# DLRM tower on one core: where the packed chunks and the weights are split, and the order of the last step

### Which function is being tuned?

```python
e = stack([tbl_f[ids[:, f]] for f in range(26)], axis=1)   # 2048 x 26 x 128
T = concatenate([r_dense[:, None, :], e], axis=1)          # 2048 x 27 x 128
Z = einsum('bnd,bmd->bnm', T, T)
z = Z[:, iu0, iu1]                                         # upper triangle, 351
h = concatenate([z, r_dense], axis=1)                      # 479
h = maximum(h @ W_top1 + b_top1, 0)                        # 512
h = maximum(h @ W_top2 + b_top2, 0)                        # 256
y = h @ W_top3                                             # 2048 x 1
```

### What does the change do?

The rest of a step begins with the first transposed chunk of the second tile. The packed chunks are split (`packed_high`, `packed_low`) after pair sets 2 and 3 of the first tile, where they were split just ahead of the first layer; writing `packed` again waits for the low part and not for the first layer's matmuls. The weights are loaded after the ids of step 1, and split during step 1 (high parts after the `rows0` chunks on ScalarE, low parts amid the pair copies on VectorE) where they were split in step 0. The last step has an order of its own: both tiles' pairs first, then the layers of the step before it. The first tables' low parts are made between the first one-hot pieces, and `row_base` is scaled by ScalarE from an integer iota.

```diff
-    REST = (("pairs0", 0), ("pairs0", 1), ("pairs0", 2), ("rows1", 0), ("pairs0", 3), ("pairs0", 4), ("pairs0", 5),
+    REST = (("rows1", 0), ("pairs0", 0), ("pairs0", 1), ("pairs0", 2), ("pairs0", 3), ("pairs0", 4), ("pairs0", 5),
             ("rows1", 1), ("pairs0", 6), ("pairs0", 7), ("mlp1", 0), ("rows1", 2), ("mlp1", 1), ("mlp1", 2),
             ("rows1", 3), ("mlp1", 3), ("mlp2", 0), ("rows1", 4), ("mlp3", 0)
             ) + tuple(("pairs1", u) for u in range(8))
+    LAST_REST = (("rows1", 0), ("pairs0", 0), ("pairs0", 1), ("pairs0", 2), ("pairs0", 3), ("rows1", 1), ("pairs0", 4),
+                 ("pairs0", 5), ("rows1", 2), ("pairs0", 6), ("pairs0", 7), ("rows1", 3), ("rows1", 4)
+                 ) + tuple(("pairs1", u) for u in range(8)
+                 ) + tuple(("mlp1", f) for f in range(4)) + (("mlp2", 0), ("mlp3", 0))
+    LOW_WEIGHTS_AFTER = {("rows1", 0): (0, 1), ("pairs0", 1): (2,), ("pairs0", 3): (3,), ("pairs0", 5): (4,)}
...
# SyncE
-                wait(sp, s_m1, KH1 * k)            (pack, last_pack; GpSimd's part too)
+                wait(sp, s_packed_lo, k)
...
+            load_ids(1, 0)
+            load_ids(1, 1)
+            load_ids(1, 2)
             for i in range(W1_PIECES):
                 sp.dma_start(w1_raw[:, i * W1_CHUNKS:(i + 1) * W1_CHUNKS],
...
-                if more:
+                if k and more:
                     load_ids(k + 1, 0)
...
# ScalarE
                     copy_chunk(k, kind, c)
+                    if k == 1 and kind == "rows0":
+                        split_high(NO + c)
...
                     elif kind == "pairs0" and n % 2 == 0:
                         copy_set(k, 0, n)
+                        if k and n == 2:
+                            packed_high(k - 1)
                     elif kind == "pairs1" and n % 2 == 0:
                         copy_set(k, 1, n)
-                        if n == 2:
+                        if n == 2 and k + 1 < STEPS:
                             dense_high(k)
                     elif kind == "mlp1":
-                        if n == 0:
-                            packed_high(k - 1)
                         mlp1(k - 1, n)
+                        if n == KH1 - 1 and k + 1 == STEPS:
+                            dense_high(k)
...
-                    if k == 0 and (kind, n) == ("pairs0", SETS - 1):
-                        for n in range(NO, N_SPLIT):
-                            split_high(n)
...
# VectorE
             for q in range(AHEAD):
                 onehot_piece(0, q)
+                if q % 2:
+                    split_low(q // 2)
...
                         copy_set(k, 0, n)
+                        if k and n == 3:
+                            packed_low(k - 1)
...
-                        if n == 0:
-                            packed_low(k - 1)
                         mlp1(k - 1, n)
...
+                    if k == 1 and (kind, n) in LOW_WEIGHTS_AFTER:
+                        for w in LOW_WEIGHTS_AFTER[(kind, n)]:
+                            split_low(NO + w)
```

More of the change, by code:

```diff
@@ L79, in bass_dlrm_tower @@
             ) + tuple(("pairs1", u) for u in range(8))
+    LAST_REST = (("rows1", 0), ("pairs0", 0), ("pairs0", 1), ("pairs0", 2), ("pairs0", 3), ("rows1", 1), ("pairs0", 4),
+                 ("pairs0", 5), ("rows1", 2), ("pairs0", 6), ("pairs0", 7), ("rows1", 3), ("rows1", 4)
+                 ) + tuple(("pairs1", u) for u in range(8)
+                 ) + tuple(("mlp1", f) for f in range(4)) + (("mlp2", 0), ("mlp3", 0))
+    assert sorted(REST) == sorted(LAST_REST)
     OFFSETS_AFTER = (("pairs0", 6), ("pairs1", 4), ("pairs1", 6))
+    LOW_WEIGHTS_AFTER = {("rows1", 0): (0, 1), ("pairs0", 1): (2,), ("pairs0", 3): (3,), ("pairs0", 5): (4,)}
     LAYERS = ("mlp1", "mlp2", "mlp3")
     def rest_of_step(k):
-        return tuple((kind, n) for kind, n in REST if k or kind not in LAYERS)
+        return tuple((kind, n) for kind, n in (LAST_REST if k == STEPS - 1 else REST) if k or kind not in LAYERS)
     def chunk_order(k):
@@ L155, in bass_dlrm_tower @@
         ident = sb("ident", [P, P], F32)
+        first_row = sb("first_row", [P, 1], I32)
         row_base = sb("row_base", [P, 1], F32)
@@ L196, in bass_dlrm_tower @@
         s_ident = sem("ident_ready")
+        s_first_row = sem("first_row_ready")
         s_row_base = sem("row_base_ready")
@@ L242, in bass_dlrm_tower @@
         N_SPLIT = len(splits)
+        assert N_SPLIT - NO == ROWS_CHUNKS
         y_dram = out.rearrange("(k b) o -> k o b", b=STEP)
@@ L321, in pack @@
                 sp.wait_ge(s_products, 16 * QUAD * (k + 1))
-                wait(sp, s_m1, KH1 * k)
+                wait(sp, s_packed_lo, k)
                 if k == 0:
@@ L336, in last_pack @@
                 sp.wait_ge(s_products_pool, 16 * (QUAD // 2))
-                sp.wait_ge(s_m1, KH1 * k)
+                sp.wait_ge(s_packed_lo, k)
                 for g in range(0, GROUPS, 2):
@@ L371, in _ @@
                     pack(k - 1)
-                if more:
+                if k and more:
                     load_ids(k + 1, 1)
                     load_ids(k + 1, 2)
+                if more:
                     load_dense(k + 1, 0)
@@ L388, in _ @@
                                     pattern=[[-1, P]], channel_multiplier=1).then_inc(s_ident, 1)
-            nc.gpsimd.iota(row_base[:], pattern=[[0, 1]], base=0, channel_multiplier=-ROWS_PER_PART,
-                           allow_small_or_imprecise_dtypes=True).then_inc(s_row_base, 1)
+            nc.gpsimd.iota(first_row[:], pattern=[[0, 1]], base=0, channel_multiplier=ROWS_PER_PART).then_inc(s_first_row, 1)
             pool.wait_ge(s_idx_first, 16)
@@ L415, in _ @@
             pool.wait_ge(s_products_pool, 16 * (QUAD // 2))
-            pool.wait_ge(s_m1, KH1 * k)
+            pool.wait_ge(s_packed_lo, k)
             for g in range(1, GROUPS, 2):
@@ L622, in _ @@
                 if k == 0:
+                    act.wait_ge(s_first_row, 1)
+                    nc.scalar.activation(row_base[:], first_row[:], ACT.Copy, scale=-1.0).then_inc(s_row_base, 1)
                     act.wait_ge(s_row_base, 1)
@@ L713, in _ @@
                 onehot_piece(0, q)
+                if q % 2:
+                    split_low(q // 2)
             for k in range(STEPS):
-                if k == 0:
-                    split_low(0)
-                    split_low(1)
                 for q in range(AHEAD, PIECES):
@@ L727, in _ @@
                         copy_set(k, 0, n)
+                        if k and n == 3:
+                            packed_low(k - 1)
                     elif kind == "pairs1" and n % 2:
                         copy_set(k, 1, n)
-                        if n == 3:
+                        if n == 3 and k + 1 < STEPS:
                             dense_low(k)
@@ L734, in _ @@
                     elif kind == "mlp1":
-                        if n == 0:
-                            packed_low(k - 1)
                         mlp1(k - 1, n)
+                        if n == KH1 - 1 and k + 1 == STEPS:
+                            dense_low(k)
                         if k + 1 < STEPS:
                             onehot_piece(k + 1, n)
-                    if k == 0 and (kind, n) == ("pairs0", SETS - 1):
-                        for n in range(NO, N_SPLIT):
-                            split_low(n)
+                    if k == 1 and (kind, n) in LOW_WEIGHTS_AFTER:
+                        for w in LOW_WEIGHTS_AFTER[(kind, n)]:
+                            split_low(NO + w)
             packed_low(STEPS - 1)
```

### Where does the old version spend its time?

The page is one execution under the profiler, slowest core; times in us unless marked ns, Lnnn a source line. Parts: engine busy times, 40 slices in busy tenths (PEclk is TensorE's granted clock), DMA queues, the critical chain, the costliest instruction groups (busy, mean ns, idle before and its releaser), DMA issues.

```text
span 436.2 us, 8138 instructions
## 1 busy us (share of the span) xinstructions
PE 365.2 (84%) x3072; PEld 350.5 (80%) x3072; DVE 236.6 (54%) x719; ACT 220.1 (50%) x311; POOL 274.9 (63%) x285
## 2 busy tenths in 40 slices
PE   0377829988999799988999899979999899989337
PEld 0477819987998799988998789978998799889336
DVE  0699346845576456834484456836583457542211
ACT  1456643555556465464546545564565555545113
POOL 6786778777757774777657773777577773710110
PEclk9999978999999999998999899999999899999858
DMA  4999561852259523851266223972287224300310
GB/s 121 236 253 242 101 132 47 154 140 76 56 111 149 101 62 82 148 126 50 56 120 161 74 56 88 135 122 54 69 156 137 54 56 97 83 20 2 63 36 0
DMA packets 47839, 43.91 MB, mean 101 GB/s; under 512 B 29306, under 2 KB 40604, under 8 KB 47802
## 3 DMA queue, kind: packets, MB, share of 16 engines
q1 hardware_dynamic: 38809, 25.04, 30.4%
q0 software_dynamic: 8992, 18.37, 16.7%
HBM read 37.84 MB, written 5.55 MB: 99 GB/s over the span
## 4 chain that ended last, share of the span: by engine, by line
PE 75%; DMA 9%; ACT 6%; SPq 3%; issue 3%; DVE 3%; POOL 1%; DVEq 0%; ACTq 0%
PE ps_vec L441 28%; PE ps_pair L474 21%; PE ps_vec L459 7%; PE ps_mlp L480 6%; PE ps_mlp L481 5%; PE ps_mlp L482 5%; DMA tab_lo_raw<-tbl 3%; DMA rows<-tbl,idx 3%; SPq L306 2%; ACT vecs L576 2%; PE ps_mlp L527 2%; DVE packed_lo L697 2%; DMA products<-prods 2%; ACT ids_bc L566 1%; ACT feat_hi L592 1%
## 5 line engine op out<-in xcount | busy, mean ns | idle before, releaser
L403 POOL DMA_INDIRECT rows<-tbl,idx x272 | 270.3, 994 | 111.9 <-issue 73.7
L441 PE MATMUL ps_vec<-onehot,tab_hi 125*128 125x256 f32 x576 | 145.7, 292 | 22.7 <-DVE tab_lo L667 17.5
L677 DVE TENSOR_SCALAR onehot<-ids_bc 125x256 fp32r<-125x256 f32 x576 | 144.4, 313 | 27.7 <-ACT ids_bc L566 10.4
L576 ACT ACTIVATE vecs<-ps_vec 128x512 f32<-128x512 f32 (+1 forms) x104 | 107.3, 1125 | 75.1 <-PE ps_vec L441 69.0
L441 PE MATMUL ps_vec<-onehot,tab_lo 125*128 125x256 f32 x576 | 141.5, 285 | 0.0
L441 PEld LDWEIGHTS ps_vec<-onehot,tab_hi 125*128 125x128 f32 x576 | 110.9, 193 | 24.9 <-issue 21.0
L474 PEld LDWEIGHTS ps_pair<-vecs 128*107 128x107 f32 x1024 | 101.0, 177 | 14.6 <-ACT vecs L576 14.6
L474 PE MATMUL ps_pair<-vecs 128*107 128x104 f32 x1024 | 104.8, 262 | 9.3 <-ACT vecs L576 9.3
L441 PEld LDWEIGHTS ps_vec<-onehot,tab_lo 125*128 125x128 f32 x576 | 111.1, 193 | 0.0
L693 DVE COPY prods<-ps_pair 107x416 f32<-107x416 f32 x64 | 37.8, 591 | 102.1 <-PE ps_pair L474 102.1
L480 PE MATMUL ps_mlp<-feat_hi,w_hi 128*128 128x256 f32 x128 | 41.7, 326 | 28.5 <-DVE packed_lo L697 28.5
(11 more groups left out here) (35 smaller groups left out, 231.0 us busy)
## 6 DMA issues: line engine op xcount, KB each, us to landing
ids_bc<-ids_onehot SPq DMA_DIRECT2D x24, 384.0 KB, 8.4
products<-prods SPq DMA_DIRECT2D x30, 169.0 KB
rows<-tbl,idx POOLq DMA_INDIRECT x272, 4.0
tab_lo_raw<-tbl SPq DMA_DIRECT2D x9, 448.0 KB
dense_in<-dense SPq DMA_DIRECT2D x16, 64.0 KB, 1.9
w_lo_raw<-w SPq DMA_DIRECT2D x4, 256.0 KB, 5.4
packed<-products SPq DMA_DIRECT2D x8, 78.0 KB
w_lo_raw<-w SPq DMA_DIRECT2D x1, 512.0 KB, 5.8
```

What stands on the lines that cost most here:

```text
L403: nc.gpsimd.indirect_dma_start(out=rows[:, i % ROW_SLOTS, :], out_offset=None, in_=tables[f], in_offset=bass.IndirectOffsetOnAxis(ap=idx[: ...
L441: mm = nc.tensor.matmul(ps_vec[j % VEC_BANKS][:, (i % 2) * STEP:(i % 2 + 1) * STEP], tab[0:TABLE_PARTS, i, row, :], onehot[0:TABLE_PARTS, ...
L576: nc.scalar.activation(dst, src, ACT.Copy).then_inc(s_vec_act, 1)
L677: mk = nc.vector.tensor_scalar(onehot[0:TABLE_PARTS, piece % RING, r, :], row_off[0:TABLE_PARTS, i, :], float(half * HALF + r), None, ALU. ...
```

### What were the times without the change?

| what | before |
|---|---|
| time, median of 3 (lowest to highest) | 439.76 us (439.38 to 441.07) |
| the profiled execution's own time, and its span | 438.1 us, 436.2 us |
| granted TensorE clock, mean | 0.957 |
| busy: TensorE, VectorE, ScalarE, GpSimd | 84%, 54%, 50%, 63% |
| chain that ended last: TensorE, DMA, ScalarE | 75%, 9%, 6% |

### What happened to the run time?

Faster: a run takes 6.6% less time than it did.

| | before | changed |
|---|---|---|
| time, median of 4 (lowest to highest) | 440.41 us (439.38 to 441.63) | 411.58 us (411.04 to 412.16) |
| profiled execution: time, span | 438.1 us, 436.2 us | 411.99 us, 410.1 us |
| mean granted TensorE clock | 0.957 | 0.963 |

The ratio is 0.9344, 95% interval 0.9313 to 0.9376: 28.8 us less by the medians, 26.1 us by the two profiled spans (the profiled execution of the kernel before took 438.1 us, less than any of its four timed ones).

The account below looks back on a forecast made before the run. TensorE was taken to set the time, busy 43.6 to 45.4 us of each 46.8 to 48.7 us step. The terms summed as 14 + 6 + 3 + 9 - 2 = 30 us, so 410 us, range 402 to 421.

Parts of the forecast that it names:

- The waits for the split: TensorE before the first layer: its wait for the split of the packed chunks goes in steps 1 to 7, 7 x 2.0 = 14 us.
- The clock: Three steps at mean clock 0.96 took 1.6 to 1.9 us more; if the waits cause it, 3 of 5 us return.
- The wait for the copy of vectors: TensorE before the first tile's pair products: a transposed chunk put ahead removes most of 9.3 us, about 6 us.
- The last step: Layers of the step before, about 8.5 us, move into the 14.5 us wait; final layers keep more clock: 9 us gained.
- Given back in step 1: VectorE in step 1 splits five weight pieces amid the pair copies, costing about 2 us.
- nothing in the start: Step 0: weights load behind the next ids; the second tile's gathers share the same traffic as before, so nothing is counted.
- GpSimd stayed just under the limit: GpSimd issues 34 gathers a step at about 1.25 us, 42.5 us, just under the new step of about 44 us.
- The packed chunks do not land late: Slower case, chance 0.03: chunks land late, ScalarE and VectorE stand behind the early split; 5 us lost in seven steps, about 445 us.

### Why was the prediction right, and where it was not?

The forecast was 410 us and the measured time is 411.58 us, against 440.41 us before. The main cause is the one that was named first: TensorE waited for the split of the packed chunks just ahead of the first layer, 14.0 us in steps 1 to 7, and the clock fell behind some of these waits. With the split moved up among the first tile's pair copies, and nothing else, the kernel before went from 439.55 to 418.62 us, 20.9 of the 28.8 us; with the split put back in steps 1 to 6, the changed kernel went from 411.58 to 430.23 us.

- **The waits for the split, forecast 14 us: right.** They stood at 28.5 us in 8 waits, one of them 14.5 us at the end, so 14.0 us in the steps (six of 2.1 us and one of 1.3 us, where 2.0 us each was reckoned). In the changed kernel only the one at the end is left.
- **The clock, forecast 3 us: too small, about 5.** Three of steps 2 to 6 ran at a mean clock of 0.96 and took 4.9 us more together than at 1.00. In the trace TensorE ran at 0.50 (1.2 of 2.4 GHz) for some 3 us right behind those waits. In all six traces without the waits, steps 2 to 6 ran at 1.00; with the waits put back four of the five ran at 0.96. With the split moved alone the waits for the copies of vectors stayed at 9.3 us, and the clock was 1.00 all the same. So it fell because of the waits for the split. The Trainium skill, page "TensorE: Matmul & The Clock Gate", section "HAM oscillation — how this bites in real kernels", tells of a matmul kernel in which a wait for a DMA that recurs with every tile of the contraction makes the clock fall every time. The traces agree in part: it fell behind three of six waits of 2.1 us in the kernel before and behind four of six where the split was put back, not behind every one.
- **The wait for the copy of vectors, forecast 6 us: too large, 2 to 3.** One transposed chunk was put ahead of the first tile's pairs to fill this wait. It takes TensorE only about half the time of the copy: 0.6 of 1.05 us of wait stayed in a step. The total fell from 9.3 to 7.0 us, and with the chunk put back to its old place it was 10.1 us.
- **The last step, forecast 9 us: the step that failed, 1 to 2.** It was reckoned that the layers of the step before would run while the last products travel. They did run there, but SyncE, which writes half of those products, goes by program order and had the store of y (the results of the step before) in front, which needs exactly these layers. The write began at 384.98 us, 11 us after the last pair products, and TensorE waited 10.4 us behind the layers. With the last step in its old order the kernel took 412.27 us, 0.7 us more (2.4 by the ratios); with the store moved behind the packing 403.98 us, 7.6 us less. The two runs lie 8.3 us apart, nearly what was forecast. The prediction counted with TensorE's, ScalarE's and VectorE's order; SyncE's doesn't appear in it.
- **Given back in step 1, forecast 2 us, and nothing in the start: no net loss is seen.** From the second tile's pairs of step 0 to those of step 1 it takes 47.5 and 47.9 us in the traces with the packed chunks split early and the weights split in step 0, and 47.9 to 48.9 us with the weights split in step 1, so about 0.7 us is given back. But the last gathers of step 0 land sooner when the ids of step 1 are loaded ahead of the weights, and the second tile's pairs begin at 61.4 to 63.1 instead of 65.2 to 67.4 us; that the gathers would fare as before was wrong. With the weights back in their old place the kernel took 412.04 us, 0.5 us more by the medians and 3 us by the ratios to the kernel before, and its span was 0.2 us longer, so the net size is open. Making the tables' low parts earlier and the new `row_base` were not undone by themselves; with the weights back in their old place the second tile's pairs of step 0 began at 65.22 us, as in the kernel before, so no gain of theirs is seen up to there.
- **GpSimd stayed just under the limit, as said.** Its waits for TensorE to free row slots fell from 36.8 to 14.5 us.
- **The packed chunks do not land late.** ScalarE waits for the packing once, at the end: 13.1 us before, 9.0 us now.

So the sum came out well because its errors partly cancelled, and that is luck: the last step gave 7 to 8 us less and the copies 3 to 4 us less than forecast, the clock 2 us and the start with step 1 3 to 4 us more. By these terms the traces come to 24 to 25 us of the 26.1 us between the two profiled spans; the rest, and the step from there to the 28.8 us between the medians, isn't attributed.

The waits of ScalarE and GpSimd that the last two points rest on, before and in the changed kernel:

```profile
ACT feat_hi L592 <- DMA packed<-products: 13.1, 1, 13.1
POOL rows L403 <- PE ps_vec L459: 36.8, 29, 5.7
```

```profile
ACT feat_hi L605 <- DMA packed<-products: 9.0, 1, 9.0
POOL rows L416 <- PE ps_vec L472: 14.5, 28, 1.8
```

### What carries over to other kernels?

A short wait that recurs in every step on the engine that bounds the kernel is worth its length and the stretch at half clock that may follow it; here 14 us of waits brought about 19 us. Where work is moved later on one engine, go through the program order of every engine and queue that waits for its result: here a store of 256 values stood in front of the transfer that the move was meant to hide, and took 7.6 us. A forecast that hits the total is no proof of its terms; reading the last step in the trace and undoing the parts one at a time showed that one of them was nearly missing.

### What did the runs show of the hardware?

Equal waits did not have equal consequences: of six waits of about 2.1 us three (in the kernel before) and four (where the split was put back in steps 1 to 6) were followed by TensorE at a granted clock of 0.50, the others by none, though the steps hold the same work. What decides between them stays open. And the order of two loads on one queue moved the landing of gathers on another: the last gathers of the first step took 13.8 to 17.5 us in landing in the three traces with the weights loaded ahead of the ids of the next step and 9.0 to 10.5 us in the five with these ids loaded first. The Trainium skill, page "Trainium Kernel Development and Optimization", section "Key Constraints", tells that transfers issued from several engines run on the same 16 DMA engines and interleave. The traces fit that in so far as the order of SyncE's loads moved the landing of GpSimd's gathers. But it is not the bytes beside them: from 48 to 64 us SyncE's queue (q1) moved 0.84 MB in the kernel before and 2.13 MB in the changed one, where the gathers landed sooner.

```profile
q1 hardware_dynamic: 944, 0.84, 42.3%
```

```profile
q1 hardware_dynamic: 1877, 2.13, 60.0%
```

The columns are packets, MB and share of the 16 engines' time, before and changed. SyncE had issued the ids of the next step last in the kernel before (from 41.55 us), and the weights last in the changed one (from 45.25 us). Why this order is the better one was not tried.
